# Constant products between TensorE's steps in the first two units of a decoder layer

## The diff under test

A function is added that issues products of the identity with the query weights into psF; nothing reads what they write. In the prologue one follows each score product of "max" of units 0 and 1, 16 follow the turn of the tail of units 0 and 1, and 16 follow each of the four turns of selected weights of unit 0: 64 + 32 + 64 = 160 products.

```diff
+            def keep_warm(times):
+
+                for n in range(times):
+                    mm(psF[:, 0:P], ident[:, :], wsq[:, WQ, :], start=True, stop=True)
...
                         mm(bank_in_turn(place, name, x, i)[:, :], QS[0:KR, head(g, j), q0:q0 + P], KS[0:KR, head(g, j), :],
                            start=True, stop=True).then_inc(s["scores"], 1)
+                        if before is None and x.loop == 0:
+                            keep_warm(1)
...
                         last.then_inc(s["tail_turned"], 1)
+                        if before is None and x.loop == 0:
+                            keep_warm(16)
...
                             last.then_inc(s["weights_turned"], 1)
+                        if before is None and x.is_unit(0):
+                            keep_warm(16)
```

## The program it belongs to

```python
x = _layernorm(x + attn(x + pe))        # attn: 16 heads, softmax over 512 keys, projection, its own norm
scores = einsum('bhsd,bhnd->bhsn', Q, K) / sqrt(8)
topk_scores, topk_indices = top_k(scores, 32)
context = sum_k softmax(topk_scores) * V[topk_indices]
x = _layernorm(x + context @ Wo.T + bo)
out = sum_e comb[:, e] * ((silu(x @ w1[e]) * (x @ w3[e])) @ w2[e])   # two of 8 comb are not 0
x = _layernorm(x + out)
```

## Baseline

| | before |
|---|---|
| time, median of 3 (lowest to highest) | 888.72 us (888.18 to 893.7) |
| the profiled execution's time | 895.1 us |
| its span | 892.7 us |
| TensorE busy | 714.8 us, 80% |
| VectorE busy | 686.5 us, 77% |
| ScalarE busy | 470.6 us, 53% |
| GpSimd busy | 313.2 us, 35% |
| mean granted clock of TensorE | 0.922 |

### One profiled run, no edit

One profiled execution on the slowest core, in us unless ns is written; L12 is line 12 of the kernel. 1 busy time (PEld: TensorE's weight loads), 2 busy tenths in 40 slices (PEclk: granted clock), 3 DMA queues, 4 the chain that ended last, 5 costly groups with the idle time before them and its releaser, 6 DMA issues.

```text
span 892.7 us, 15439 instructions
## 1 busy us (share of the span) xinstructions
PE 714.8 (80%) x4590; PEld 493.7 (55%) x4590; DVE 686.5 (77%) x3925; ACT 470.6 (53%) x922; POOL 313.2 (35%) x302
## 2 busy tenths in 40 slices
PE   3698543688789878988788878988898778699796
PEld 2144221345566456755565556745665457588685
DVE  4676399689967998789967998699968995995200
ACT  3076522267355853486346844585448636655643
POOL 6001215021432355341523363332524145433353
PEclk9589756679999999999999999999999999989999
DMA  5600446200010116000010135000010001000000
GB/s 168 153 3 8 159 183 172 47 9 2 0 36 2 32 60 160 1 15 1 2 35 3 31 94 126 2 13 1 11 28 8 1 1 36 1 8 1 6 1 6
DMA packets 24589, 36.25 MB, mean 41 GB/s; under 512 B 2687, under 2 KB 22067, under 8 KB 22323
## 3 DMA queue, kind: packets, MB, share of 16 engines
q1 hardware_dynamic: 23787, 28.98, 12.7%
q10 hardware_dynamic: 720, 6.30, 1.8%
HBM read 25.45 MB, written 9.62 MB: 39 GB/s over the span
## 4 chain that ended last, share of the span: by engine, by line
DVE 49%; PE 29%; issue 8%; ACT 6%; DMA 4%; POOL 4%; SPq 1%; DVEq 0%; POOLq 0%; ACTq 0%
DVE Sc L1172 21%; PE bank L794 12%; DVE top_next L1177 10%; PE bank L800 5%; DVE top_first_sb L1157 4%; DVE nmax L1117 4%; PE bank L670 4%; DVE Ec L1184 2%; DVE yT L1088 1%; POOL hh L1049 1%; PE bank L686 1%; PE bank L750 1%; POOL rstd L974 1%; DVE stats L1078 1%; ACT xe_mem L815 1%
## 5 line engine op out<-in xcount | busy, mean ns | idle before, releaser
L1049 POOL TENSOR_TENSOR hh<-xe_mem 128x512 f32<-128x512 f32 x128 | 164.8, 1288 | 285.4 <-ACT xe_mem L815 273.9
L1117 DVE TENSOR_REDUCE nmax<-bank 128x1 f32<-128x512 f32 x256 | 163.9, 684 | 50.3 <-PE bank L670 49.7
L1172 DVE MATCH_REPLACE8 Sc<-top_next,Sc 128x77 f32<-128x77 f32 x768 | 161.0, 223 | 0.0
L800 PE MATMUL bank<-hh,w_sb 128*128 128x256 f32 x512 | 135.2, 387 | 20.4 <-POOL hh L1049 20.4
L815 ACT ACTIVATE xe_mem<-bank 128x512 f32<-128x512 f32 x128 | 76.3, 596 | 142.1 <-PE bank L794 142.1
L794 PE MATMUL bank<-x2T,w_sb 128*128 128x256 f32 x512 | 136.6, 390 | 1.4 <-ACT xeT L815 1.4
L794 PE MATMUL bank<-xeT,w_sb 128*128 128x256 f32 x512 | 135.9, 389 | 0.4 <-DVE nmax L1117 0.4
L800 PEld LDWEIGHTS bank<-hh,w_sb 128*128 128x128 f32 x512 | 94.8, 192 | 42.7 <-POOL hh L1049 28.0
L867 ACT ACTIVATE pool_mem<-bank 128x512 f32<-128x512 f32 x192 | 104.2, 639 | 25.1 <-PE bank L686 24.7
L1177 DVE MAX8 top_next<-Sc 128x8 f32<-128x77 f32 x768 | 116.2, 224 | 0.0
L670 PE MATMUL bank<-KS,QS 96*128 96x512 bf16 x256 | 102.4, 435 | 14.0 <-DMA QS<-parts_q 10.5
(11 more groups left out here) (135 smaller groups left out, 923.2 us busy)
## 6 DMA issues: line engine op xcount, KB each, us to landing
w_sb<-in_w ACTq DMA_DIRECT2D x3, 2048.0 KB, 12.8
parts_k<-kq_p SPq DMA_DIRECT2D x12, 384.0 KB, 2.7
KS<-parts_k SPq DMA_DIRECT2D x24, 192.0 KB
QS<-parts_q SPq DMA_DIRECT2D x24, 192.0 KB
pool_mem<-parts_qc SPq DMA_DIRECT2D x21, 192.0 KB
parts_q<-kq_p SPq DMA_DIRECT2D x12, 128.0 KB, 1.8
parts_qc<-qc_p SPq DMA_DIRECT2D x24, 64.0 KB, 1.6
pool_mem<-in_x SPq DMA_DIRECT2D x4, 256.0 KB, 2.9
```

The lines of the kernel that those rows point to most:

```text
L800: last = mm(psF[:, 0:U], w2[:, e, 2 * c2 + k, :], hh[:, i % 2, k * U:(k + 1) * U], start=(i == 0 and k == 0), stop=(i == NF - 1 and k == 1))
L1049: tt(hh[:, i % 2, :], sg[:, i % 2, :], h3s[:, i % 2, :], ALU.mult).then_inc(s["hidden_done"], 1)
L1117: v.tensor_reduce(nmax[:, g, j, t:t + 1], ring[place % RING][:, :], AX.X, ALU.max, negate=True).then_inc(s["maxed"], 1)
L1172: v.match_replace(tile, top, tile, TAKEN).then_inc(s["select_step"], 1)
```

## Expected

VectorE's reductions were taken to bound the ramp, TensorE from 50 us, later VectorE's selection, then TensorE again from 160.02 us. Terms 1.2 + 3.1 + 2.1 + 1.5 - 2 - 4 = plus 1.9 gave 890.5 us, range 881 to 898.

## Measured

Run time went up by 1.3%.

| | before | after |
|---|---|---|
| time, median (lowest to highest) | 891.06 us (888.18 to 893.7, 4 runs) | 905.49 us (901.1 to 907.3, 4 runs) |
| the profiled execution's time, its span | 895.1, 892.7 us | 904.58, 902.4 us |
| TensorE busy | 714.8 us, 80% | 744.9 us, 83% |
| VectorE busy | 686.5 us | 685.9 us |
| mean granted clock of TensorE | 0.922 | 0.934 |

The kernel became slower: the ratio is 1.0126, with a 95% interval of 1.0088 to 1.0164. The quotient of the two medians is larger, 1.016, because two of the four times before were as low as 888 us; against 893.88 us, the median of 35 further executions of the kernel before, 905.49 us is 1.013. The mean granted clock went up, and the time went up with it.

A forecast was written before the change was run, and what follows sets the result against it.

The forecast's parts named there:

- unit 0's maxima, less what the clock gives back before 45 us: Ramp: 32 fillers mostly hide behind VectorE's reductions, plus 1.2 us; an earlier clock rise returns some 2 us.
- unit 1's maxima: From 50 us, where TensorE binds: some 24 of 32 fillers fall on the chain, plus 3.1 us.
- the block behind that turn: 16 fillers behind the turn at 86.28 us, ahead of the query product; idle 2.24 us before them unfilled: plus 2.1 us.
- unit 1's turn and the first three turns of selected weights: Second unit's turn and first three selections: fillers fall beside VectorE's work, cost 0.
- the block behind the fourth, less what the clock gives back from 160 us: Last 16 fillers, at 160 us, on the chain: plus 1.5 us; warmer TensorE from 160 to 190 us returns 4.
- the price of a filler: Fillers on TensorE: 131 ns each, from eight f32 products of their shape taking 1.05 us at 133 us.
- what the clock gives back: TensorE's raised clock: some 2 us back before 45 us, and 4 us between 160 and 190 us.
- the half-clock price of 250 ns: TensorE at 160.02 us, still slow: eight 128x128 f32 transposes take 2.00 us, 250 ns each.
- a clock that would not rise: Strongest way to slower: three blocks of 16, 4 us each, delay the chain, nothing returns: 902 us; chance of slower 0.15.
- a clock that holds through 190 us: TensorE from 160 us: if the clock holds through 190 us, about 882 us; chance of faster 0.20.

## Looking back

### Why the prediction was wrong

The prediction was 890.5 us, no change within 1%, with 881 to 898 as its range; the kernel took 905.49 us against 891.06, a ratio of 1.0126. It started from 888.72 us, the median of three executions, so as ratios its forecast was 1.002 and its upper bound 1.010. The fillers, as the constant products are called here, stand one behind each score product of the maxima of units 0 and 1, and in blocks of 16 behind the turn (the transposes) of the tail of units 0 and 1 and behind each of the four turns of unit 0's selected weights.

**The main cause.** TensorE works through its steps in order, and a filler takes its place among them whether or not there is idle time to fill. Two of the places have none. Behind the maxima of unit 1, from 50 us on, TensorE was busy for 10.00 of 10 us before the change; with those 32 fillers alone the kernel took 1.0049 of the time before, and the turn of unit 0's tail came 4.3 us late. Behind that turn the query product of the cross-attention waits in line, and its result goes on to the first selection; with those 16 fillers alone the ratio was 1.0024, and the block held the chain for 5.20 us. With these 48 of the 160 the ratio was 1.0075; with the other 112 it was 1.0001 (0.9974 to 1.0028).

Step by step, by the starts in the traces before and after the change:

| step of the forecast | counted, us | measured, us |
|---|---|---|
| unit 0's maxima, less what the clock gives back before 45 us | 1.2 - 2 = -0.8 | 0.0 (first score product to first value product: 21.65 against 21.66) |
| unit 1's maxima | 3.1 | 4.2 (from there to the turn of unit 0's tail: 39.85 against 35.69) |
| the block behind that turn | 2.1 | 3.5 (from there to the first selection: 20.72 against 17.24) |
| unit 1's turn and the first three turns of selected weights | 0 | 0.2 (from there to the fourth turn of weights: 56.69 against 56.50) |
| the block behind the fourth, less what the clock gives back from 160 us | 1.5 - 4 = -2.5 | 1.7 (from there to the second unit's selection: 36.86 against 35.16) |
| sum | 1.9 | 9.5 |

Two terms failed: the price of a filler, and what the clock gives back.

**The price of a filler: wrong, and the step that failed first.** The prediction took 131 ns for a filler, from a row of eight instructions of the same shape that took 1.05 us. Those eight were four products, so the same row gives 262 ns. The row of that line over the whole kernel before (durations in ns: least, median, most) counts 32, where the program has four products for each of four batches:

```profile
L660 PE MATMUL bank<-wsq,pool_mem x32: 272/275/275, 13.0 to 521.9; 128*128 128x128 f32 x32
```

An f32 product is two matmul instructions here, and an f32 transpose, from which the half-clock price of 250 ns was taken, is one. A block of 16 fillers took 3.57 us at full clock, 223 ns each; at half clock one filler took 0.43 us. For the 24 and the 16 fillers that the prediction itself put on the chain, 223 ns instead of 131 makes 8.9 us instead of 5.2. The Trainium skill, "FP8 and Floating Point Precision", section "TensorE Precision Notes", says that a true f32 product makes four passes through the array; this trace agrees, since 223 ns are about four of the 57 ns that a bf16 filler of the same columns took. With all fillers in bf16 the ratio fell from 1.0126 to 1.0012.

**Unit 1's maxima: the mechanism right, the size off.** It was rightly counted that TensorE ends the waits there: four fillers between two value products moved these from 2.93 to 3.75 us apart.

**The block behind the turn of unit 0's tail: the same.** It was rightly seen that the idle 2.24 us lie ahead of the turn, where the fillers do not reach. The block cost 5.20 us on the chain, since the clock fell inside it; in the program with these two places alone the clock stayed full and the block cost 3.57 us. Which of the two an execution gets was not forecast, and no run shows what decides it. That only 3.5 us of the 5.20 are left at the first selection is in part the transfer of the queries, which took 4.42 us instead of 5.25, and not the clock.

**What the clock gives back: 6 us counted, about 3 measured.** Before 45 us the forecast was 1.2 us lost and 2 us won. The sixteenth reduction of the maxima did end 1.0 us later (11.38 us after the first score product, against 10.36), though by another working than the prediction's: each filler cost 0.43 us and not 0.25, but only until the clock rose at about 33 us. By the first value product that 1.0 us had come back, and no more, for VectorE was busy for 9.4 to 9.9 of 10 us from 30 to 50 us, at either clock. In a program with fillers behind unit 0's maxima but not behind unit 1's, the turn of unit 0's tail moved by less than 0.1 us. From 160 to 180 us the clock was 1.00 and 0.99 instead of 0.68 and 0.66. The fourth turn of weights took 0.90 instead of 2.00 us and the product behind it 0.57 instead of 1.08, so 1.6 us came back there, against a block of 3.57 us that stood between the two; up to the second unit's selection it is 1.9 us (3.57 - 1.7). From 180 to 190 us, where the forecast had TensorE on the chain at half clock, the clock was 0.50, as before. The Trainium skill, "TensorE: Matmul & The Clock Gate", section "Loop structure matters more than you think", says that the loop nest decides whether matmuls stay warm; the trace agrees, 0.50 again once the blocks end.

The chance of slower by over 1% was set at 0.15 with 902 us as its price, for a clock that would not rise and blocks at 250 ns a filler. That the time came near that price was luck: the clock rose, and the fillers took 1.7 times what had been counted. The 882 us for a clock that holds through 190 us do not follow from the terms either: with 7 us back instead of 4 they give 887.6.

What stays open is the part of the loss beyond the two places, 1.0126 against 1.0075. The intervals do not resolve it; in the traces the stretch from the first to the second selection, in which the later blocks stand, took 93.6 us with all fillers and 91.0 to 91.8 us in the five traces without those blocks, so about 2 us belong to them.

### What to carry to other kernels

Filling an engine's waits with idle work is free only where the engine waits after the filler and the waiting is longer than the filler. Look at each place for what stands next in that engine's line: here 48 of 160 fillers stood before work that others waited for, and made most of the loss. Ask too which engine ends the waits in the stretch that is to run faster: raising the clock of one that only keeps pace with another (VectorE busy for 19.3 of 20 us) moved the next mark by less than 0.1 us. And take the price of an instruction from a row whose count has been set against the number of operations in the source.

### What the runs showed of the hardware

- One f32 product with 128 columns is two matmul instructions and 223 ns at full clock; a bf16 one is one instruction and 57 ns; an f32 transpose of that size is one instruction.
- TensorE's granted clock was 0.50 or 1.00 of 2.4 GHz, with values between only for stretches in which it changed (0.84 from 30 to 40 us). It rose at about 33 us with an f32 filler behind each score product, which made TensorE busy without a gap from 28.76 us. Without fillers it rose at about 50 us: TensorE had waited some 0.2 us behind each product (604 ns for a reduction, 0.43 us for a product), 1.42 us at 40 us and 0.62 us at 45 us, and was busy without a gap from 45.00 us. With bf16 fillers it rose at about 34 us and fell again at about 41 us, after TensorE had waited for 1.58 us at 40 us.
- Whether the clock fell behind the turn of unit 0's tail differed between the traces. TensorE had waited 2.1 to 2.3 us ahead of the turn in all eight; the clock then fell to 0.50 in six of them, ahead of the query product, and stayed at 1.00 in two. A block of 16 f32 fillers there took 5.20 us in the one case and 3.57 us in the other.
- The same work took different times from one execution to another. The stretch from the second selection to the end, which no filler reaches, took between 694.5 (864.51 - 170.04) and 700.3 us (870.22 - 169.93) in the eight traces, and the kernel before ranged from 888.4 to 899.0 us in 35 executions. An effect of 4 us is seen more surely in a mark within the trace than in one time.
